# A graph network's MLP stage: the last bias row moved to TensorE, matrix stacking moved off GpSimd, and load order changed

### What does this kernel compute?

```python
for i in range(4):
    y = _cond_layer_norm(x, cond, s1_w[i], s1_b[i], b1_w[i], b1_b[i])
    x = x + _sparse_attention(y, ...)             # 4 heads of 128
    y = _cond_layer_norm(x, cond, s2_w[i], s2_b[i], b2_w[i], b2_b[i])
    y = relu(y @ m_w1[i] + m_b1[i]) @ m_w2[i] + m_b2[i]
    x = x + y
# cond layer norm: xn * (1 + cond @ sw + sb) + (cond @ bw + bb)
```

### What does the change do?

The second bias row is multiplied into each `down` product's PSUM sum by one more matmul: a matrix `two_rows`, with ones in rows 0 and 32, times `bias_r`, which holds the rounded bias row (ScalarE's copy) and in rows 32 to 63 its remainder (VectorE's subtraction). GpSimd's second bias add is gone; the skip add stays. The next block's first conditioning matrices are rounded by ScalarE after the sixth `up` result and their remainders made by VectorE after nine chunks of the mix. In the load order, chunks 18 and 19 and the remaining chunks precede the loads of bias rows and second matrices respectively.

```diff
@@ SyncE
 def load_block(i):
     sp.dma_start(brow[:], ...); sp.dma_start(bcol[:]..., ...)
+def load_second_matrices(i):
     sp.wait_ge(cw_ready, at(i, 2, 1))
     sp.dma_start(stage, a["cw2"][i]).then_inc(stage_in, 16)
...
-    sp.dma_start(stage, a["cw1"][i + 1]).then_inc(stage_in, 16)
     if i + 1 < BLOCKS:
-        basis_chunks(4, EARLY)
+        sp.dma_start(stage, a["cw1"][i + 1]).then_inc(stage_in, 16)
+        basis_chunks(4, EARLY + 2)
         sp.wait_ge(lin_full, g["up"][-1].full)
         load(1, "wq", i + 1)
         sp.wait_ge(lin_full, g["down"][0].full)
-        sp.wait_ge(xbias_done, 2 * i + 2)
+        sp.wait_ge(xbias_done, i + 1)
+        sp.wait_ge(bias_made, i + 1)
         load_block(i + 1)
-        basis_chunks(EARLY, BASES)
+        basis_chunks(EARLY + 2, BASES)
+        load_second_matrices(i + 1)
...
     else:
-        sp.wait_ge(cw_ready, 2 * BLOCKS + 1)
         sp.wait_ge(turned_ready, 2 * BLOCKS * T)
         ... wx loads
         basis_chunks(4, EARLY)
-        sp.wait_ge(xbias_done, 2 * BLOCKS + 1)
+        sp.wait_ge(xbias_done, BLOCKS)
+        sp.wait_ge(bias_made, BLOCKS)
@@ GpSimd
+    if half:
+        if i == BLOCKS - 1:
+            ... wait for the norm and skip_in
+            nc.gpsimd.tensor_tensor(x[:, 0:T - 1, :], x[:, 0:T - 1, :], skip_x, ALU.add)
+            nc.gpsimd.tensor_tensor(x[:, T - 1, :], x[:, T - 1, :], skip_x_last, ALU.add).then_inc(skip_done, 1)
+        continue
-    nc.gpsimd.tensor_tensor(x[:], x[:], brow[:, 1 + half:2 + half, :].to_broadcast([P, T, D]),
+    nc.gpsimd.tensor_tensor(x[:], x[:], brow[:, 1:2, :].to_broadcast([P, T, D]),
                             ALU.add).then_inc(xbias_done, 1)
-    if half:
-        stack_matrices(0, at(i, 32, 48))
-        nc.gpsimd.drain().then_inc(cw_ready, 1)
-        continue
@@ VectorE
     low_parts(0, None, None if i else two_counts)
+    dve.wait_ge(bias_hi, i + 1)
+    V.tensor_tensor(bias_r[32:64, :], brow[32:64, 2, :], bias_r[32:64, :].bitcast(F32),
+                    ALU.subtract).then_inc(bias_made, 1)
...
-    mix_lite(0, EARLY)
-    dve.wait_ge(xbias_done, 2 * i + 2 if i + 1 < BLOCKS else 2 * BLOCKS + 1)
+    mix_lite(0, EARLY // 2)
+    if i + 1 < BLOCKS:
+        dve.wait_ge(cw_hi, i + 1)
+        for rows in (slice(32, 64), slice(96, 128)):
+            V.tensor_tensor(cw[rows, 0:2, :], stage[rows], cw[rows, 0:2, :].bitcast(F32), ALU.subtract)
+        V.drain().then_inc(cw_ready, 1)
+    mix_lite(EARLY // 2, EARLY)
+    if i + 1 == BLOCKS:
+        dve.wait_ge(skip_done, 1)
@@ ScalarE
     high_parts(0)
+    A.activation(bias_r[:], brow[:, 2, :], ACT.Copy).then_inc(bias_hi, 1)
...
     for n, job in enumerate(g["up"]):
         ... ReLU
+        if n == 5 and i + 1 < BLOCKS:
+            act.wait_ge(stage_in, at(i, 32, 48))
+            A.activation(cw[:, 0:2, :], stage, ACT.Copy).then_inc(cw_hi, 1)
@@ TensorE
+    pe.wait_ge(bias_made, i + 1)
     def down(t):
-        row_product(g["down"][t], hidT, t, w[2])
+        job = g["down"][t]
+        reuse(job)
+        mm(lin_ps(job, P, D), two_rows[:], bias_r[:], start=True, stop=False)
+        for k in range(KD):
+            last = mm(lin_ps(job, P, D), hidT[:, k, t * P:(t + 1) * P], w[2][:, k, :],
+                      start=False, stop=(k == KD - 1))
+        last.then_inc(lin_full, 1)
```

More of the change, by code:

```diff
@@ L301, in build @@
         xbias_done = sem("xbias_done")
+        skip_done = sem("skip_done")
+        cw_hi = sem("cw_hi")
+        bias_hi = sem("bias_hi")
+        bias_made = sem("bias_made")
         out_done = sem("out_done")
@@ L401, in build @@
         mrow = sl("mrow", [128, N], F32R)
+        bias_r = sl("bias_r", [P, D], F32R)
+        two_rows = sl("two_rows", [P, P], F32R)
         bcol = sl("bcol", [128, 3, KD], F32)
@@ L497, in _ @@
             load_block(0)
+            load_second_matrices(0)
             sp.wait_ge(bucket_placed, GROUPS)
@@ L658, in _ @@
                         nc.gpsimd.drain().then_inc(cw_ready, 1)
-                    pool.wait_ge(xn_ready, at(i, 2 * T, T * (half + 1)))
+                    if half:
+                        if i == BLOCKS - 1:
+                            pool.wait_ge(xn_ready, at(i, 2 * T, 2 * T))
+                            pool.wait_ge(skip_in, 32)
+                            nc.gpsimd.tensor_tensor(x[:, 0:T - 1, :], x[:, 0:T - 1, :], skip_x, ALU.add)
+                            nc.gpsimd.tensor_tensor(x[:, T - 1, :], x[:, T - 1, :], skip_x_last, ALU.add).then_inc(skip_done, 1)
+                        continue
+                    pool.wait_ge(xn_ready, at(i, 2 * T, T))
                     pool.wait_ge(blkc_in, at(i, 32, 32))
-                    nc.gpsimd.tensor_tensor(x[:], x[:], brow[:, 1 + half:2 + half, :].to_broadcast([P, T, D]),
+                    nc.gpsimd.tensor_tensor(x[:], x[:], brow[:, 1:2, :].to_broadcast([P, T, D]),
                                             ALU.add).then_inc(xbias_done, 1)
[L664 to L668, removed]
-                    if half:
-                        stack_matrices(0, at(i, 32, 48))
-                        nc.gpsimd.drain().then_inc(cw_ready, 1)
-                        continue
                     for h in range(HEADS):
@@ L880, in _ @@
             V.memset(condS[:, N:N + 2].bitcast(F32), 0.0)
+            V.memset(two_rows[:].bitcast(F32), 0.0)
             V.memset(ident_r[:].bitcast(F32), 0.0)
@@ L883, in _ @@
             V.tensor_copy(ident_r[:, 0:P], ident[0:P, 0:P])
+            V.memset(two_rows[0:1, :].bitcast(F32), 1.0)
+            V.memset(two_rows[32:33, :].bitcast(F32), 1.0)
             V.drain().then_inc(blk_done, 1)
@@ L1015, in _ @@
                     if h == 1:
-                        dve.wait_ge(xbias_done, at(i, 2, 1))
+                        dve.wait_ge(xbias_done, i + 1)
                     for j in range(2 * T):
```

### What did one profiled run look like?

One profiled execution on the slowest core, in us unless ns is written; L12 is line 12 of the kernel. 1 busy time (PEld: TensorE's weight loads), 2 busy tenths in 40 slices (PEclk: granted clock), 3 DMA queues, 4 the chain that ended last, 5 costly groups with the idle time before them and its releaser, 6 DMA issues.

```text
span 3186.9 us, 32021 instructions
## 1 busy us (share of the span) xinstructions
PE 2920.2 (92%) x11830; PEld 1894.8 (59%) x11830; DVE 1862.6 (58%) x3327; ACT 793.4 (25%) x1145; POOL 898.7 (28%) x730
## 2 busy tenths in 40 slices
PE   5878899999899999899999899999967799899999
PEld 1345567776457776457777456777534456566555
DVE  9999755556734555855554765554765788503111
ACT  1154442223112223112222212222221212213221
POOL 6632413344113343223333222334420500000100
PEclk9989899999999999999999999999988899999999
DMA  3000110001400000400000410000253144101001
GB/s 80 17 7 1 40 53 0 27 1 44 119 20 1 1 27 34 114 21 14 1 27 14 116 40 14 1 27 1 92 142 102 40 131 140 56 4 63 14 1 33
DMA packets 69063, 133.70 MB, mean 42 GB/s; under 512 B 10804, under 2 KB 11195, under 8 KB 68908
## 3 DMA queue, kind: packets, MB, share of 16 engines
q1 hardware_dynamic: 63372, 119.62, 12.7%
q0 software_dynamic: 5536, 12.03, 1.2%
HBM read 120.70 MB, written 10.92 MB: 41 GB/s over the span
## 4 chain that ended last, share of the span: by engine, by line
PE 76%; DVE 13%; DMA 4%; DVEq 2%; issue 2%; ACT 1%; POOLq 1%; POOL 1%; SPq 0%; ACTq 0%
PE ps L1504 12%; PE ps L1616 10%; PE ps L1731 9%; PE ps L1760 9%; PE ps L1495 7%; PE ps L1658 4%; PE ps L1589 3%; PE ps L1604 3%; PE ps L1606 3%; PE ps L1607 3%; PE ps L1605 3%; PE ps L1457 2%; PE ps L1752 2%; PE ps L1521 2%; DVE onehot_src L895 2%; DMA lite_ring<-in_basis 2%
## 5 line engine op out<-in xcount | busy, mean ns | idle before, releaser
L687 POOL TENSOR_TENSOR pacc<-pacc,prob 125x628 f32<-125x628 f32 (+1 forms) x288 | 406.5, 1411 | 381.4 <-DVE prob L1024 381.4
L1504 PE MATMUL ps<-yT,w 128*128 128x416 f32 (+1 forms) x1152 | 437.3, 536 | 18.8 <-DVE qk_lo L961 11.6
L970 DVE CUSTOM_DVE_ANT_0 ps<-ps,typed 125x628 f32<-125x628 f32 x320 | 260.2, 824 | 234.0 <-PE ps L1589 233.5
L1616 PE MATMUL ps<-prob,big 125*128 125x314 f32 x1280 | 392.5, 428 | 4.6 <-DVE prob L1024 4.6
L1327 ACT ACTIVATE prob<-ps 125x628 f32<-125x628 f32 x320 | 221.9, 693 | 630.9 <-PE ps L1607 630.9
L1760 PE MATMUL ps<-pieces,counts_r 125*125 125x512 f32 x1400 | 353.8, 407 | 1.7 <-DVEq L1120 1.6
L1504 PEld LDWEIGHTS ps<-yT,w 128*128 128x128 f32 x1152 | 225.9, 198 | 204.9 <-issue 193.1
L1024 DVE SCALAR_TENSOR_TENSOR prob<-prob,typed 125x628 f32<-125x628 f32 x320 | 260.0, 812 | 122.7 <-ACT prob L1327 122.7
L1760 PEld LDWEIGHTS ps<-pieces,counts_r 125*125 125x125 f32 x1400 | 257.1, 186 | 79.3 <-issue 17.4
L1604 PE MATMUL ps<-qk_hi 128*125 128x314 f32 x640 | 293.9, 459 | 0.1
L1616 PEld LDWEIGHTS ps<-prob,big 125*128 125x128 f32 x1280 | 228.2, 190 | 60.5 <-DVE prob L1024 9.2
(11 more groups left out here) (207 smaller groups left out, 4602.1 us busy)
## 6 DMA issues: line engine op xcount, KB each, us to landing
lite_ring<-in_basis SPq DMA_DIRECT2D x120, 256.0 KB, 2.7
basis<-in_basis SPq DMA_DIRECT2D x120, 256.0 KB, 2.6
w<-in_m_w SPq DMA_DIRECT2D x8, 1024.0 KB, 6.7
w<-in_wk SPq DMA_DIRECT2D x5, 1024.0 KB, 5.5
oT<-in_cw SPq DMA_DIRECT2D x9, 512.0 KB, 6.2
w<-in_wv SPq DMA_DIRECT2D x4, 1024.0 KB, 5.9
w<-in_wq SPq DMA_DIRECT2D x4, 1024.0 KB, 6.5
w<-in_wo SPq DMA_DIRECT2D x4, 1024.0 KB, 5.5
```

What stands on the lines that cost most here:

```text
L687: nc.gpsimd.tensor_tensor(pacc[:, c0:c0 + nn], pacc[:, c0:c0 + nn], prob[:, n % 3, p0:p0 + nn], ALU.add).then_inc(psum_done, 1)
L970: V.tensor_tensor_reduce(out=score_ps(s.slot), in0=score_ps(s.slot), in1=in_quarters(mneg[:, t, c0:c0 + HALF]), scale=1.0, scalar=-BIG, op ...
L1504: last = mm(lin_ps(job, 128, nn), weight[:, k, m * 128:(m + 1) * 128], lhs[:, k, c0:c0 + nn], start=(k == 0), stop=(k == KD - 1))
L1616: last = mm(o_halves[:, b, :], vrow[:, t, h * DH:(h + 1) * DH], prob[:, n % 3, b * QUARTER:(b + 1) * QUARTER], start=(t == 0), stop=(t == ...
```

### How fast was the old version?

| what | value |
|---|---|
| time, median of 3 runs | 3189.87 us (3188.07 to 3192.56) |
| profiled execution | 3188.7 us, span 3186.9 us |
| mean granted TensorE clock | 0.962 of full |
| TensorE busy | 2920.2 us (92%) |
| VectorE busy | 1862.6 us (58%) |
| ScalarE, GpSimd busy | 793.4 us (25%), 898.7 us (28%) |
| TensorE idle before `down` products (L1495), until VectorE's add of L1066 | 50.9 us in 7 waits, the longest 21.4 us |
| GpSimd's bias add over all of `x` (L662) | 8 times, 11.0 us each |

### What was expected?

VectorE, not TensorE, was taken to be last between the up and down products. Blocks 1 to 3 win 11 us each, 33 together, and block 4 wins 24: together 57 us, so 3133 us, range 3117 to 3153.

### Did it help?

The edit saved 1.7% of the run time.

The kernel after takes 3135.45 us (median of 4 runs, 3132.70 to 3138.32) against 3191.22 us before in the same session (3188.07 to 3192.77): ratio 0.9827, 95% interval 0.9810 to 0.9844. That is 55.8 us less, where 57 had been forecast.

What follows compares the result with a forecast made beforehand.

Steps and rivals of the forecast that it cites:

- both TensorE waits of blocks 1 to 3: Between up and down products: VectorE's first down add comes at about 1310, both waits go, about 10 us a block.
- What causes them: GpSimd's bias add delays the first down add (1314.6); chunk 18, behind the row loads, idles VectorE 8.76 us before the second.
- TensorE's slow restarts: After waits for down adds, eight TensorE instructions take 5.87 us instead of 3.43; blocks 1 to 3 win 4 us each.
- What VectorE gets in exchange: In the mix, VectorE gains two subtractions, about 3 us, and a wait of a few us for ScalarE's copy.
- GpSimd's long add holds VectorE's first instruction: At the mix's start, two VectorE instructions take 12.72 us while GpSimd's bias add runs; the change removes that 11.02 us add.
- Block 4, forecast at 24 us: VectorE's mix ends about 24 us earlier, with one GpSimd add less and no stacking ahead of chunk loads; later layers follow.
- The price of the pass: The new TensorE pass in the down products costs about 0.23 us a tile, 2.3 us a block.
- the making of the bias row: Preparing the bias row for the new pass costs some 0.5 us in each of blocks 1 to 3.
- the chunk is late behind the rows: In the old load order chunk 18 arrives behind the row loads and keeps VectorE idle for 8.76 us.

### Why was the prediction right, and where its weights were off?

The forecast was 3133 us with 3117 to 3153 around it; measured were 3135.45. The main cause of the gain is that VectorE no longer comes last between the two MLP products of each block. Its stage fell from 91.9 to 80.8 us on average in blocks 1 to 3 and from 97.7 to 73.9 us in block 4, together 57.2 us; 4.3 us were given back elsewhere in the profiled pair. So the stages gave what the forecast had for them, and the part outside them was missed. That the total came so close (55.8 us against 57) is in part luck, as the two profiled executions lie 52.9 us apart.

- That both TensorE waits of blocks 1 to 3 go: right. No wait for a `down` add is left, of 50.9 us. The first add was forecast 38.4 us after the mix's start and came at 37.9; TensorE's product ends the wait for it.
- What causes them: right for each wait. The prediction named GpSimd's instruction for the first and the chunk behind the row loads for the second. With the old load order put back in the finished kernel TensorE's first wait was gone and the second, 6.2 to 7.3 us, was there; with the new order alone in the kernel before, the first stayed (2.4 to 2.8 us) and the second was gone. Which of them counts it did not say. In blocks 1 to 3 it is the load order, alone worth 8.3 of the 11.1 us: the first of these kernels took 90.4 us a stage and the second 83.6, of 91.9 before and 80.8 after. With the order new, either move off GpSimd is enough for the rest: 80.4 us with the bias add still on GpSimd, 80.8 with the stacking still on it.
- That TensorE's slow restarts go, forecast at 4 us a block: right. What made them slow is the clock, which the prediction did not name. Behind the second wait of block 2 the granted clock was 0.51 over 7 us; in the stages of blocks 1 to 3 TensorE stood at the lower of its two levels for 6.8, 10.2 and 10.2 us, and in the kernel after for none. Half of that, 3.4 to 5.1 us a block, is an estimate of what it cost.
- What VectorE gets in exchange, "about 3 us" of subtractions and a wait of "a few us" for ScalarE's copy: 2.45 and 4.88 us. In blocks 1 to 3 VectorE still had 3.2 to 3.6 us to spare at the first add.
- That GpSimd's long add holds VectorE's first instruction: right. Without it two mixing instructions take 0.87 us, with the 11 us add beside them 11.09 us (in a kernel with only the bias put back), and in block 4, beside the skip add of 9.94 and 1.45 us, 11.01. The Trainium skill, "SBUF — State Buffer", section "Who interferes with whom", has it that a VectorE instruction in a mode that uses both of its ports, as `tensor_scalar` can, and a GpSimd instruction lock each other out: whoever issues first keeps the shared ports for its whole instruction. The traces agree: GpSimd's add starts 0.6 us before the mix, and VectorE's first instruction ends 0.3 us after it.
- Block 4, forecast at 24 us: 23.8. With the bias add alone put back it took 83.3 us, so 9.4 us are the bias add's. The other 14.4 (97.7 to 83.3) came with what that kernel shares with the one after: no stacking for a fifth block, and chunk loads that no longer wait for it. Those two were not run apart, but the traces tell them apart at the first add, which comes 13.8 us earlier: VectorE's wait of 8.33 us for a chunk is gone, and the mix itself, without the stacking beside it, is 5.6 us shorter. The wait in the kernel before:

```profile
2308.27 1.41 DVE L1051 SCALAR_TENSOR_TENSOR lite_acc<-lite_ring,att_w,lite_acc 128x512 f32<-128x512 f32 x2 [8.33 <-DMA lite_ring<-in_basis]
```

- The price of the pass, 0.23 us a tile: measured 0.23 to 0.24 for eight of ten tiles in blocks 1 to 3, by the time from its start to the next product's, and 0.31 or more in block 4. In blocks 1 to 3 it eats what the bias move brings: 80.8 us with the pass, 80.4 with the add back on GpSimd.
- The term that missed is what is lost outside the stages. The forecast had only the making of the bias row there, "some 0.5" a block. Its two instructions take 0.62 and 0.68 us a block, but the stretches ahead of the stages grew by 4.3 us in all. Most of that goes with the granted clock: TensorE stood at the lower level for 150.2 us of them instead of 136.5, and in work with unchanged code the kernel after fell back five times by 1.6 to 1.7 us, once at a clock of 0.90 instead of 0.95 over 35 us, against one gain of 3.1 us. The kernel before with the new load order only, which makes no such row, had these stretches 7.7 us longer, with 157.0 us at the lower level. The finished kernel with the old order and the rows' load cut in two, which makes the row and stood there for 136.5 us, had them 2.4 us longer: 0.6 a block. Why the clock fell at other places is open.

That the chunk is late behind the rows was forecast; why a 256 KB chunk took 10 us to come was not. In the old order it queued behind 750 KB of bias rows, broadcast to 125 partitions. Cut into loads of 112 and 13 partitions, with order and bytes unchanged, the chunk was there 4.95 us after its issue instead of 10.0, VectorE's wait for it fell from 9.69 to 5.53 us, and the kernel took 3146.3 us instead of 3165.0. Moving only the 512 KB of second matrices from ahead of it shortened the stages by 1.8 us and left the time at 3165.2 us. The load over 125 partitions kept the DMA engines busy to 0.29 of their time where it ran alone, the two loads to 0.80.

### What carries over to other kernels?

When two things hold the same engine one behind the other, ask of each wait which of them ends it, and try each repair alone: here one repair in the load order brought most of blocks 1 to 3, one of two others was enough for the rest, and only the last block needed the bias moved. Before moving a load, look at how it is spread: behind a load over 125 partitions VectorE waited 9.7 to 10.8 us for the next chunk, behind the same bytes as 112 and 13 partitions 5.1 to 5.6 us. A wait that leaves TensorE idle can cost more than its length: here each second wait of about 7 us came with 6.8 us at the lower clock level. An instruction of another engine that seems off the path can still hold the critical one for its whole length; look for a row whose duration equals the other's remaining time.

### What did the runs show of the hardware that was not expected?

- Where only the 125-partition broadcast ran, the DMA engines' mean busy share was 0.29 and the rate 104 GB/s; with the same bytes as 112 and 13 partitions they were 0.80 and 270 GB/s. What was left of the loads behind the broadcast ran at 0.32 to 0.33 as well.
- The step between two executions of the same score products was 1.64 us, at a granted clock of 0.95 against 0.90 over 35 us, with no difference in code. Five such steps in one pair of kernels came to 8.3 us, as much as the new load order gives in one block.
